# Pairing the first batch's mixing with the last queries and values, and norm and FFN by half batches

**Profiler page.** One profiled execution on the slowest core, in us unless ns is written; L12 is line 12 of the kernel. 1 busy time (PEld: TensorE's weight loads), 2 busy tenths in 40 slices (PEclk: granted clock), 3 DMA queues, 4 the chain that ended last, 5 costly groups with the idle time before them and its releaser, 6 DMA issues.

```text
span 1038.8 us, 14176 instructions
## 1 busy us (share of the span) xinstructions
PE 838.6 (81%) x5209; PEld 550.8 (53%) x5209; DVE 651.8 (63%) x1284; ACT 484.7 (47%) x772; POOL 380.4 (37%) x364
## 2 busy tenths in 40 slices
PE   5669959998999988998666548789898779797964
PEld 4535525454444434444233227688786667575843
DVE  4967658787888878877737748676642243334231
ACT  0347748776777757764534423344443013131311
POOL 1024438675776557843323414354343000000000
PEclk9569989999999999999879869999995569898988
DMA  5000000000000000000000001000000000000000
GB/s 113 0 1 1 2 0 1 1 1 2 1 1 1 19 4 1 1 2 0 1 11 23 1 0 29 2 1 1 1 2 1 4 1 1 23 1 23 2 22 23
DMA packets 8632, 8.33 MB, mean 8 GB/s; under 512 B 4950, under 2 KB 7181, under 8 KB 8565
## 3 DMA queue, kind: packets, MB, share of 16 engines
q1 hardware_dynamic: 5109, 6.51, 2.2%
q10 hardware_dynamic: 3456, 0.93, 0.6%
HBM read 5.04 MB, written 2.30 MB: 7 GB/s over the span
## 4 chain that ended last, share of the span: by engine, by line
PE 57%; DVE 18%; issue 12%; POOL 6%; ACT 5%; DMA 1%; ACTq 0%; POOLq 0%; DVEq 0%
PE p_y L736 25%; PE bank L1595 11%; PE bank L1613 5%; PE p_l L704 3%; ACT geluf L416 3%; PE bank L1637 3%; PE bank L1768 2%; DVE ringA L568 2%; DVE ringB L568 2%; POOL ringB L348 2%; POOL ringA L348 2%; PE bank L1639 1%; DMA y<-in_L_tok_cw 1%; DVE y L509 1%; DVE front L493 1%
## 5 line engine op out<-in xcount | busy, mean ns | idle before, releaser
L736 PE MATMUL p_y<-ringA,wT 128*128 128x500 f16 (+1 forms) x1095 | 254.8, 380 | 22.3 <-DVE ringA L568 22.3
L348 POOL CAST ringA<-geluf 128x1000 f16<-128x1000 f32 x117 | 152.2, 1303 | 114.0 <-ACT geluf L416 60.9
L736 PEld LDWEIGHTS p_y<-ringA,wT 128*128 128x128 f16 x1095 | 102.1, 98 | 134.4 <-DVE ringA L568 27.5
L438 ACT COPY y<-p_y 128x500 f32<-128x500 f32 (+1 forms) x204 | 110.7, 543 | 114.0 <-PE p_y L736 113.0
L736 PE MATMUL p_y<-ringB,wT 128*128 128x500 f16 (+1 forms) x621 | 141.0, 372 | 25.1 <-DVE ringB L568 22.9
L568 DVE TENSOR_TENSOR ringA<-geluf,ringA 128x1000 f16<-128x1000 f32 x117 | 147.6, 1263 | 18.8 <-POOL ringA L348 18.1
L416 ACT ACTIVATE geluf<-y,coef 128x1000 f32<-128x1000 f32 (+1 forms) x92 | 110.3, 1203 | 71.0 <-DVE ringA L568 31.2
L416 ACT ACTIVATE geluf<-p_l,coef 128x1000 f32<-128x1000 f32 x96 | 113.8, 1187 | 22.6 <-DVE ringA L568 16.6
L607 DVE BATCH_NORM_STATS2 bstA<-y 128x6 f32<-128x500 f32 (+2 forms) x124 | 80.4, 649 | 59.1 <-ACT y L438 57.5
L348 POOL CAST ringB<-geluf 128x1000 f16<-128x1000 f32 x63 | 87.6, 1391 | 67.2 <-ACT geluf L416 57.3
L736 PEld LDWEIGHTS p_y<-ringB,wT 128*128 128x128 f16 x621 | 57.6, 99 | 93.4 <-DVE ringB L568 32.4
(11 more groups left out here) (319 smaller groups left out, 1319.3 us busy)
## 6 DMA issues: line engine op xcount, KB each, us to landing
out<-fcn SPq DMA_DIRECT2D x4, 558.0 KB
y<-in_x SPq DMA_DIRECT2D x2, 844.4 KB
y<-in_L_tok_cw ACTq DMA_DIRECT2D x4, 192.0 KB, 7.9
fcn<-in_L_ffn_w_fc SPq DMA_DIRECT2D x1, 576.0 KB, 4.0
front<-in_L_ffn_w_proj SPq DMA_DIRECT2D x1, 384.0 KB, 3.6
front<-in_L_attn_W_qkv SPq DMA_DIRECT2D x1, 288.0 KB, 3.1
front<-in_L_ffn_w_proj SPq DMA_DIRECT2D x1, 192.0 KB, 4.7
y<-in_x SPq DMA_DIRECT2D x2, 90.5 KB
```

The costliest lines, as they stand in the source:

```text
L348: pool.tensor_copy(ring_rows(u, 0, 2, first_row(u)), split_ap(geluf, u)).then_inc(hi_done, 1)
L438: nc.scalar.copy(y_out(t), p_y[:, t.bank, 0:t.size]).then_inc(evac_done, 1)
L736: last = pe.matmul(o, lhs, rhs, start=(m == 0), stop=(m == len(ops) - 1))
```

**Old kernel.**

- time, median of 3 (lowest to highest): 1043.82 us (1043.74 to 1044.66)
- the profiled execution: its own time, its span: 1040.51 us, 1038.8 us
- PE busy: 838.6 us (81%)
- DVE, ACT, POOL busy: 651.8 us (63%), 484.7 us (47%), 380.4 us (37%)
- chain that ended last, by engine: PE 57%, DVE 18%, issue 12%, POOL 6%, ACT 5%
- mean granted TensorE clock: 0.895 of full speed

**Computes.**

```python
h = tower(x)                                   # six strided convolutions with group norm and gelu
# attention, on the layernormed h; 12 heads, 16 wide, 44 features each
q1 = features(q, is_query=True)                # exp(proj(q) - diag - max over features) + EPS
k1 = features(k, is_query=False)               # the max is taken over everything: all batches
kv = einsum('bhnm,bhnd->bhmd', k1, v)
ksum = sum(k1, axis=2)
z = 1.0 / einsum('bhnm,bhm->bhn', q1, ksum)
out = einsum('bhnm,bhmd->bhnd', q1, kv) * z[..., None]     # "mixing"
h = h + out @ W_proj + b_proj
# FFN, on the layernormed h ("second norm"); 192 -> 768 -> 192
h = h + (gelu(layernorm(h) @ W0.T + b0) @ W1.T + b1)       # W0, W1 are weights times mixing coefficients
```

**Modification.** The second loop's body becomes a function `mix_step(b, s)` on each engine. Batch 0's steps 0 to 4 run inside the last pass of the first loop (b = 4, r = 1..5), each behind that pass's queries and values; steps 5 to 7 follow it. The turning of the FFN weights is cut into four parts, one in each of batch 0's steps 0 to 3, through two PSUM banks in place of four. The second norm is done by halves (three row groups), the first half's statistics in step 4 and its scaling in step 5. Of batch b's FFN, the first half's turn and hidden layers run in steps 5 to 7 of batch b's own mixing, the rest in steps 0 to 4 of the next batch. The last batch's first outputs run at the end of its own step 7. For batch 0 the projection uses one PSUM bank in place of two. The buffers in the old `dk` are laid out anew, with `at`, `atT`, `kvt` and `xn` in its first half.

```diff
-    FILL = [[], part("turn", 0, 0) + part("hidden", 0, 0, 1), part("hidden", 0, 2, 3), part("hidden", 0, 4, 5), part("out", 0, 0, 1, 2),
-            part("turn", 1, 0) + part("hidden", 1, 0, 1), part("hidden", 1, 2, 3, 4, 5), part("out", 1, 0, 1, 2)]
+    FILL_PREV = [part("out", 0, 0, 1, 2), part("turn", 1, 0) + part("hidden", 1, 0, 1), part("hidden", 1, 2, 3), part("hidden", 1, 4, 5), part("out", 1, 0, 1, 2), [], [], []]
+    FILL_OWN = [[], [], [], [], [], part("turn", 0, 0), part("hidden", 0, 0, 1, 2, 3), part("hidden", 0, 4, 5)]
+
+    def fill(b, s):
+
+        last = b == B - 1 and s == R + 1
+        prev = [] if b == 0 or (b == B and s == 0) else [(b - 1, FILL_PREV[s])]
+        own = [] if b == B else [(b, FILL_OWN[s] + (FILL_PREV[0] if last else []))]
+        return prev + own
+
+    def proj_bank(b, r):
+
+        return PROJ[0] if b == 0 else PROJ[r % 2]
...
         for b in range(B):
-            norm2_var.wait(pool, b, 1)
-            pool.tensor_tensor(rs[:, 0, :], rs[:, 0, :], mhalf[0:P, :], ALU.pow).then_inc(norm2_pow.sem, 1)
+            for half in range(2):
+                norm2_var.wait(pool, b, half + 1)
+                at_ = slice(3 * half, 3 * half + 3)
+                pool.tensor_tensor(rs[:, 0, at_], rs[:, 0, at_], mhalf[0:P, at_], ALU.pow).then_inc(norm2_pow.sem, 1)
...
+        def mix_step(b, s):          # VectorE
+
+            if b < B and s < R:
+                r = s
+                mixed_mm.wait(v, b, r + 1)
...
+            if b >= 1 and s == 0:
+                norm2(b - 1, 1)
+            if b < B and s == 5:
+                norm2(b, 0)
+            if b < B and s >= 2:
...
+            if b == 0 and s < 4:
+                low_weights(s)
+            if b < B and s in (4, 7):
+                attn_out_kept.wait(v, b, s - 1)
+                norm2_var_of(b, s // 7)
+            for f, work in fill(b, s):
+                forward(f, work)
+            if b + 1 < B and s == 4:
+                weights(b + 1)
...
                 if b == B and r == 0:
+                    v.wait_ge(factors_kept, 1)
+                    v.wait_ge(made, MADE_ALL)
+                    weights(0)
                     prepare_forward()
+                if b == B and r >= 1:
+                    mix_step(0, r - 1)
...
-        turn_forward()
...
+        def mix_step(b, s):          # TensorE
+
...
+            if b == 0 and s < 4:
+                turn_weights(s)
+            if b < B and s >= 2:
+                r = s - 2
...
+                attn_out_kept.wait(pe, b, r if b == 0 or (b == 1 and r == 0) else r - 1)
+                mm(bank[0:P, proj_bank(b, r), 0:E], [(atT[k][:, r % 2, :], wpr[k][:, :]) for k in range(2)], attn_out_mm)
+            for f, work in fill(b, s):
...
+                forward(f, work)
...
+                if b == B and r >= 1:
+                    mix_step(0, r - 1)
         values(B - 1, R - 1)
-        turn_forward()
...
+        for s in range(R - 1, R + 2):
+            mix_step(0, s)
+        for b in range(1, B + 1):
             for s in range(R + 2):
...
+                mix_step(b, s)
```

More of the change, by code:

```diff
@@ L880, in transformer @@
     kvt = later(2 * HEADS * VW)[0:2 * M, :].rearrange("p (b n) -> p b n", b=2)
+    xn = later(R * 2 * C)[0:P, :].rearrange("p (r e) -> p r e", r=R)
+    assert spot[0] <= R * FE
+    xc = later(R * P).bitcast(F16).rearrange("p (s t) -> p s t", s=2)
+    xd = later(HALF).bitcast(F16)
+    hid = later(HT * HALF).rearrange("p (t n) -> p t n", t=HT)
     osb = fcn[0:P, :, :]
@@ L1138, in query, with turned, forward, high_weights @@
             S.activation(q1T(b, g, half * HALF, HALF), bank[0:2 * M, QX, 0:HALF], ACT.Exp, scale=unscale[0:2 * M, 0:1]).then_inc(q_exp.sem, 1)
+        def turned(b, half):
+            turned2_mm.wait(act, b, half + 1)
+            at_ = slice(half * HALF, (half + 1) * HALF)
+            S.copy(xc[:, 0, at_], bank[:, FORWARD[0], 0:HALF]).then_inc(turned2_high.sem, 1)
+            S.copy(xd[:, at_], bank[:, FORWARD[1], 0:HALF]).then_inc(turned2_high.sem, 1)
+        def forward(f, work):
+            for what, half, t in work:
+                if what == "turn":
+                    turned(f, half)
+                if what == "hidden":
+                    if t == 0:
+                        ffn_out_mm.wait(act, f, 3 * half)
+                    hidden_mm.wait(act, f, HT * half + t + 1)
+                    S.activation(hid[:, t, :], bank[:, FORWARD[t % 2], 0:HALF], GELU, bias=bfc[:, t:t + 1], scale=unscale[:, 2 + t:3 + t]).then_inc(hidden_kept.sem, 1)
+        def high_weights(n):
+            rn = (C, E1)[n]
+            act.wait_ge(forward_turned, n + 1)
+            S.copy(w0T[n][0:rn, 0, 0:512], bank[0:rn, 2, :]).then_inc(w0_high, 1)
+            S.copy(w0T[n][0:rn, 0, 512:768], bank[0:rn, 3, 0:256]).then_inc(w0_high, 1)
+        def mix_step(b, s):
+            if b < B and 0 <= s - 1 < R:
+                r = s - 1
+                mixed_turned_mm.wait(act, b, r + 1)
+                attn_out_mm.wait(act, b, r - 1)
+                S.copy(atT[0][:, r % 2, :], bank[0:C, MIXED_T, 0:P]).then_inc(mixed_turned_kept.sem, 1)
+                S.copy(atT[1][0:E1, r % 2, :], bank[0:E1, MIXED_T, 128:128 + P]).then_inc(mixed_turned_kept.sem, 1)
+            if b == 0 and s < 2:
+                high_weights(s)
+            for f, work in fill(b, s):
+                forward(f, work)
         act.wait_ge(made, MADE_ROWS)
@@ L1172, in scalar @@
                     S.activation(factor[:, :], nm[:, :], ACT.Exp, scale=-1.0, bias=nst[:, 0:1]).then_inc(factors_kept, 1)
[L1173 to L1197, removed]
-            for s in range(R + 2):
[L1199 to L1206, removed]
+                if b == B and r >= 1:
[3 more added lines that the diff above has]
+        for b in range(1, B + 1):
+            for s in range(R + 2):
+                mix_step(b, s)
     chain = [0]
@@ L1342, in prepare_forward, with low_weights @@
             v.tensor_tensor(bfc[:, :], bfc[:, :], mix[:, 0, :], ALU.mult)
[L1344 to L1356, removed]
+        def low_weights(k):
+            v.wait_ge(forward_turned, k + 1)
+            if k < 2:
+                rn = (C, E1)[k]
+                v.wait_ge(w0_high, 2 * k + 2)
+                v.tensor_tensor(w0T[k][0:rn, 1, 0:512], bank[0:rn, 2, :], w0T[k][0:rn, 0, 0:512], ALU.subtract)
+                last = v.tensor_tensor(w0T[k][0:rn, 1, 512:768], bank[0:rn, 3, 0:256], w0T[k][0:rn, 0, 512:768], ALU.subtract)
+            else:
+                for p in ((0, 1), (2,))[k - 2]:
+                    for s, (e0, e1) in enumerate(SEG):
+                        last = v.tensor_tensor(w1T[:, 2 * p:2 * p + 2, e0:e1], bass.AP(bank, (2 + p % 2) * 512 + e0, [[BW, C], [E, 2], [1, e1 - e0]]),
+                                               buf(mix_row, C, [[1, 2], [0, e1 - e0]], off=s * HT + 2 * p), ALU.mult)
             last.then_inc(forward_kept, 1)
@@ L1378, in maxima, with weights @@
             v.tensor_tensor(t2[64:C, half, :], bank[64:C, VB, 0:HALF], t2[64:C, half, :], ALU.subtract).then_inc(t2_low.sem, 1)
+        def weights(b):
+            kv_kept.wait(v, b, 1)
+            link(v, v.tensor_scalar(kvt[:, b % 2, :], kve[:, b, 0:HEADS * VW], factor[0:2 * M, b:b + 1], None, ALU.mult))
+            link(v, v.scalar_tensor_tensor(out=kvt[:, b % 2, :], in0=kve[:, b, HEADS * VW:], scalar=FEPS, in1=kvt[:, b % 2, :], op0=ALU.mult, op1=ALU.add))
+            if b >= 2:
+                mixed_mm.wait(v, b - 2, R)
+            v.tensor_tensor(kvm[:, b % 2, :, :], kvt[:, b % 2, :].rearrange("p (g c) -> p g c", g=GR), kvmask[:, :, :], ALU.mult).then_inc(kvm_kept.sem, 1)
@@ new lines, in lowered, with norm2_var_of @@
+        def lowered(b, half):
+            at_ = slice(half * HALF, (half + 1) * HALF)
+            turned2_high.wait(v, b, 2 * half + 1)
+            v.tensor_tensor(xc[:, 1, at_], bank[:, FORWARD[0], 0:HALF], xc[:, 0, at_], ALU.subtract).then_inc(turned2_low.sem, 1)
+            turned2_high.wait(v, b, 2 * half + 2)
+            v.tensor_tensor(xd[E1:C, at_], bank[E1:C, FORWARD[1], 0:HALF], xd[E1:C, at_], ALU.subtract).then_inc(turned2_low.sem, 1)
+        def norm2_var_of(b, half):
+            rows_ = range(3 * half, 3 * half + 3)
+            for r in rows_:
+                last = v.bn_stats(st[:, r, :], res[:, b, r, :])
+            link(v, last)
+            for r in rows_:
+                last = v.bn_aggr(mv[:, r, :], st[:, r, :])
+            link(v, last)
+            v.tensor_scalar(rs[:, 0, 3 * half:3 * half + 3], mv[:, 3 * half:3 * half + 3, 1], EPS, None, ALU.add).then_inc(norm2_var.sem, 1)
@@ new lines, in norm2 @@
+        def norm2(b, half):
+            norm2_pow.wait(v, b, half + 1)
+            if b >= 1:
+                turned2_mm.wait(v, b - 1, half + 1)
+            for r in range(3 * half, 3 * half + 3):
+                v.tensor_scalar(xn[:, r, 0:C], res[:, b, r, 0:C], mv[:, r, 0:1], rs[:, 0, r:r + 1], ALU.subtract, ALU.mult)
```

(207 more changed lines are left out.)

6 lines of the change are left out of this document (1 added, 5 removed).

**Predicted.** From about 777 us on, TensorE's order of work was taken to set the time; 7 us (first-mixing waits) + 20 us (norm gaps) + 10 us (clock) = 37 us, so 1043.8 - 37 = 1007 us, range 992 to 1024 us.

**Effect.** The edit saved 4.7% of the run time.

| | before | after |
|---|---|---|
| time, median (lowest to highest) | 1043.78 us (1043.33 to 1044.66) | 992.99 us (991.27 to 998.06) |
| ratio, 95% interval | | 0.9529 (0.9491 to 0.9568) |
| profiled execution: time, span | 1040.51 us, 1038.8 us | 992.50 us, 990.8 us |
| PE busy | 838.6 us | 821.0 us |
| mean granted clock | 0.895 | 0.92 |

The kernel is 50.8 us faster, 14 us more than the 37 us predicted. PE's instructions on the page are as many as before (5209), yet their busy time is 17.6 us shorter: the same work ran at a higher clock.

What follows compares the result with a forecast made beforehand.

Steps and rivals of the forecast that it cites:

- The two terms for the waits: TensorE's idle time: 7 us from the passage into the first mixing, 20 us from the whole-batch norms.
- the term for the clock: TensorE at clock 0.50 in the first mixing and behind norm gaps: pairing returns 8 us at the start, norms 2 us.
- The waits ahead of the first mixing: From last queries to first mixing: other work stands in front of each of TensorE's three waits, taking away 7 us.
- The norm gaps: Around each whole-batch norm, four times, 6.65 us idle; halves hide work under neighbours' mixing and FFN, 5 us each, 20 us.
- The wait for turn, copy and subtract: Hand-over turn, copy, subtract, hidden in the norm by halves: claimed to stay, with the scaling before step 5's turn.
- roughly 60 us of slow work: TensorE work at half clock, of which the pairing was expected to give back only a part.
- The way to a slower kernel: Gaps in nearly every step keep the clock at 0.50 through much of four batches: adds 47 us, near 1054 us; slower 0.06.

**Why the prediction was right, and where it was short.**

The kernel went from 1043.8 to 993.0 us; 1007 us was predicted, with 992 to 1024 us as the range: the time lies only 1 us inside the range's lower end, and the gain is 50.8 us where 37 us were forecast. The two terms for the waits came out; the term for the clock was about half of what was measured, and only the width of the range covered that. The main cause of the gain is that TensorE waits less, and that with the waits gone it also runs faster. From the turning of the last key maxima to TensorE's last matmul, the stretch fell from 253.3 to 203.5 us: idle time from 50.0 to 19.7 us, and busy time, for the same matmuls, from 203.3 to 183.8 us. "Spread turning" below means that the FFN weights are turned in four parts between the first mixing steps, in place of one piece ahead of them. Each half of the change alone, and the kernel with filled gaps:

| kernel | median | ratio | stretch | busy | idle | mean clock |
|---|---|---|---|---|---|---|
| before | 1043.8 us | | 253.3 us | 203.3 us | 50.0 us | 0.80 |
| half-batch norm and FFN alone, weights turned in one piece | 1012.0 us | 0.971 | 224.0 us | 197.3 us | 26.7 us | 0.84 |
| pairing (first mixing inside the last queries and values, with spread turning) alone | 1018.3 us | 0.977 | 229.5 us | 187.3 us | 42.2 us | 0.86 |
| whole change | 993.0 us | 0.953 | 203.5 us | 183.8 us | 19.7 us | 0.91 |
| before, six gaps filled with throwaway matmuls | 1024.2 us | 0.983 | 235.8 us | 211.8 us, filler included | 24.0 us | 0.91 |

The ratios are to the kernel before as timed beside each (1042.4 to 1043.8 us). Stretch, busy, idle and clock are of one profiled execution each.

Point by point:

- *The waits ahead of the first mixing (1.28, 3.09 and 3.19 us) give 7 us.* Right in size. With the pairing and the spread turning alone, idle time fell by 7.8 us; with the half batches alone and the weights turned in one piece, the two long waits stayed, 3.1 and 3.0 us. But the prediction put the mixing and the turning together, and it was the spread turning that took those two away: with the half batches and the spread turning, and the first mixing still behind the last queries, they were gone and the 1.28 us wait was still there.
- *The norm gaps give 20 us, 5 of each.* Right, slightly small. Four gaps of 5.3 to 5.8 us became five waits of 0.4 to 1.5 us, 4.8 us in all, which is 17.5 us less, and 3.6 us came from the hand-over waits; the half batches alone took 23.3 us of idle time away (50.0 less 26.7). The wait for turn, copy and subtract stayed for the most part, as foreseen: 14.0 us in total before, 10.4 us after.
- *The clock gives back 10 us, 8 at the start and 2 at the norms.* This is the term that was mis-sized. Busy time fell by 19.5 us in the whole change, by 16.0 us with the pairing alone (8 foreseen) and by 6.0 us with the half batches alone (2 foreseen). The granted clock was low for 102 us before, where the prediction had roughly 60 us of slow work, and for 37 us after. The prediction took the clock for a part that the moved work might get back; but with each norm gap, and with the pair of waits at the start, went a slow stretch longer than the idle time. With the first norm gap of 5.5 us went 10 us at 0.51, from inside the gap on, with TensorE busy for 5.7 us of them; with the two waits of 3.1 and 3.2 us went 30 us at 0.50, in which TensorE was busy for 26.8 us. Half of 26.8 us is 13.4 us, by estimate the larger part of the pairing's 16.0 us, for that stretch went as a whole.
- *That the slow stretches hang on the gaps* is shown by the kernel before with throwaway matmuls in six gaps: none of its own work is moved or removed, and it takes 1024.2 us in place of 1042.4 us, ratio 0.983, with the clock low for 44 us in place of 102 us. With only the two gaps at the start filled, and with about 6 us more filler than fits, the first 24 mixing matmuls took 2.71 us in place of 5.22 us.
- *The way to a slower kernel, the clock low through the four batches because of finer hand-overs,* did not come. The waits that are left are at most 1.7 us long, and behind them stand three short slow stretches of 3, 3 and 7 us; behind other waits of 1.7 us the clock stayed high.

The Trainium skill, page "TensorE: Matmul & The Clock Gate", section "HAM oscillation — how this bites in real kernels", tells of the same double price for a kernel whose matmuls wait for transfers: the wait lets the clock drop, and the next burst is slow; it advises to restructure the loop so that the matmuls keep together. With that the traces here agree: 102 us at the low level became 37 us.

The gains are almost, not quite, separate: 0.9713 x 0.977 = 0.949 against 0.953 measured, whose interval begins at 0.949. How much of the pairing's gain belongs to the spread turning and how much to the mixing inside the loop's last pass stays open. The half batches with the spread turning, mixing behind the loop, took 1005.3 us, which would give about 7 and 12 us. But in its trace the stretch took 206.5 us, against 203.5 us with the whole change, with 19.9 us idle against 19.7 us; 7.2 us more were lost ahead of the stretch, to a low clock in work that no version changes, and the last queries ran at full clock instead. Whether that low clock belongs to the version isn't shown. What the traces do show is that the mixing inside the last pass took, on balance, no idle time away beyond what the spread turning and the half batches had. And part of its reach is not used: the first slow stretch, 24 us with TensorE busy for 22.5 us, is in the kernel after as well, and it stood there with all six gaps filled too (31 us, busy for 27.3 us), so it doesn't hang on them.

**What to carry to other kernels.**

Price an idle gap on TensorE at its own length and, if the slow stretch that the profile shows with it hangs on the gap, at half of TensorE's busy time in that stretch; here the second part was 19.5 us of 49.8 us. To learn whether a slow stretch hangs on a gap, fill the gap with matmuls whose result nobody reads, and size them by what one takes on the chip: the fill shows the clock's share before anything is restructured. And where two halves of a change are tested alone, look for a third piece that either may contain, as the spread turning here: it alone removed the two waits of 3 us that the pairing was meant to cover.

**What the hardware showed.**

- The clock did not come back with activity alone, or not soon. With the half batches and the spread turning, TensorE was busy for 36.96 of 37.0 us (803.3 to 840.3 us) and the granted clock was 0.50 throughout. In the kernel before, the mixing ran without a pause from 820.8 us and got the full clock only at about 843.5 us. With the norm gaps it came back within about 10 us of its fall although TensorE was busy for only 5 to 8 us of them. The Trainium skill, page "TensorE: Matmul & The Clock Gate", section "What's actually happening", says that "activity releases the throttle"; these two traces show long stretches of full activity in which it did not.
- The first fall of the clock in the stretch came 3 to 4 us behind the turning of the last key maxima in seven of the eight traces, and in one (half batches with spread turning) only 19 us behind it, with the same short waits of 0.55 and 0.31 us behind the turning. So the time of the fall is not set by the waits alone, and a single profile places it only roughly.
- An f32 matmul of a 128x128 identity with 128 columns shows as two instructions and took about 0.23 us at full clock: 46 of them took 10.5 us.
